# A convolution on quarters of the TensorE array, with halved statistics, in a hybrid of convolution, attention and mixture of experts

### What does this kernel compute?

```python
x = x + conv_block(group_norm(x, 32 groups), kernel)      # x: 32 images, 56 x 56 x 64
    # kernel * 1.001 / (|kernel| + 0.001), 3 x 3, SAME, then relu
t = x.reshape(32, 3136, 64)
t = t + attention(layer_norm(t), Wk, bk, Wq, bq, Wv, bv, Wr, br)
    # per image: flat = t.reshape(64, 3136); 8 heads of 8 channels;
    # K = softmax over positions, Q = softmax over a head's channels,
    # context = K V^T, att = context^T Q, out = Wr att + br
t = t + ffn(layer_norm(t), Wg, bg, W1, b1, W2, b2)
    # 8 experts, the two best per token, softmax of their two logits,
    # gelu(x W1[e] + b1[e]) W2[e] + b2[e], hidden size 256
```

### What was edited?

The third row of the convolution is no longer computed batch by batch. After the first two rows of an odd batch, the third rows of it and of the even batch before it are computed together, each on 64 partitions: the even batch on the lower half, the odd one on the upper, and the two images on the two column halves. The weights of the third row are therefore loaded on both halves. Statistics are taken of every second image row on each half of the partitions, and four small matmuls instead of two combine them, now over both halves. The zeros at the edges of `xpad` are written in turn 0 alone. The tokens of a pair are loaded in seven parts, each after its part of the buffer was read, instead of in one. All slots of the static order are new; among them `route_d` and `sorted` have a lag of one turn instead of two.

```diff
     ("cv", CONV_BATCHES, 0, dict(
-        pe=(57.29, 62.98, 82.72, 94.73, 103.22, 107.54, 129.95, 137.06,),
-        act=(64.53, 68.79, 87.6, 105.73, 108.1, 112.45, 142.5, 150.85,))),
-    ("tok", ((),), 0, dict(
-        sp=(140.16,))),
+        pe=(59.413, 67.228, 84.799, 88.45, 101.562, 104.689, 130.949, 135.156,),
+        act=(67.765, 68.45, 91.017, 91.13, 116.875, 117.255, 138.819, 138.839,))),
+    ("tok", BATCHES, 0, dict(
+        sp=(159.431, 160.56, 160.56, 160.56, 160.56, 162.031, 162.409,))),
...
-    ("route_d", ((),), 2, dict(
-        dve=(0.41,))),
+        dve=(149.777,))),
+    ("route_d", ((),), 1, dict(
+        dve=(159.63,))),
...
     ("ids", ((),), 1, dict(
-        pool=(109.03,))),
-    ("sorted", ((),), 2, dict(
-        pool=(2.8,))),
+        pool=(118.696,))),
+    ("sorted", ((),), 1, dict(
+        pool=(141.498,))),
...
-                if name == "tok" and not (isinstance(n, int) and n == 0):
-                    sp.wait_ge(*at("xn_act", n, 0))
+                if name == "tok" and n > 0:
+                    sp.wait_ge(*at("xn_act", n - 1, a[0] + 1))
                     sp.sem_inc(S["loading"], 1)
-                    load_tok(n)
...
+                weight(conv_raw[h, 3:6, :], conv[2].rearrange("x ci co -> ci x co"))
...
 
-            def load_tok(n):
-                src = xp[row(n)]
-                if not isinstance(n, int):
-                    src = src.rearrange("o i m -> (o i) m")
-                src = src.rearrange("i (p j c) -> (i p) j c", p=64, c=C)
-                sp.dma_start(x_tok[:, :, :], src).then_inc(S["x_loaded"], 16)
+            def load_tok(n, b):
+                js = slice(JB * b, JB * b + JB)
+                src = xp[n].rearrange("i (p j c) -> (i p) j c", p=64, c=C)
+                sp.dma_start(x_tok[:, js, :], src[:, js, :]).then_inc(S[f"x_loaded{b}"], 16)
...
-            const(pool.memset(pair_mean[:, :], 0.0))
-            const(pool.memset(pair_diff[:, :], 0.0))
-            for m, signs in ((pair_mean, (0.5, 0.5)), (pair_diff, (0.5, -0.5))):
-                for half in range(2):
-                    for u in range(2):
-                        v = m[64:128, 64 * half:64 * half + 64].rearrange("p (g u) -> p g u", u=2)
-                        const(pool.affine_select(out=v, in_=v, compare_op=ALU.not_equal, fill=signs[u], base=-u,
-                                                 pattern=[[-2, 32], [0, 2]], channel_multiplier=1))
-
+            const(pool.memset(part_sums[:, :, :], 0.0))
+            for m, signs in enumerate(((1, 1, 1, 1), (1, -1, 1, -1), (1, 1, -1, -1), (1, -1, -1, 1))):
+                for rows_of in range(2):
+                    for half in range(2):
+                        for u in range(2):
+                            v = part_sums[64 * rows_of:64 * rows_of + 64, m, 64 * half:64 * half + 64] \
+                                .rearrange("p (g u) -> p g u", u=2)
+                            const(pool.affine_select(out=v, in_=v, compare_op=ALU.not_equal,
+                                                     fill=0.25 * signs[2 * rows_of + u], base=-u,
+                                                     pattern=[[-2, 32], [0, 2]], channel_multiplier=1))
...
                 elif name == "gs":
                     pe.wait_ge(*at("gn_dve", n, 4))
-                    pe.matmul(dst[:, 0:4], pair_mean[:, :], gn[:, 0:4], start=True, stop=True)
-                    ins = pe.matmul(dst[:, 4:8], pair_diff[:, :], gn[:, 0:4], start=True, stop=True)
+                    for m in range(4):
+                        ins = pe.matmul(dst[:, 4 * m:4 * m + 4], part_sums[:, m, :], gn[:, 0:4], start=True, stop=True)
                 elif name == "cv":
                     b = a[0]
                     last_row = min(CROWS * b + CROWS, HW - 1)
                     pe.wait_ge(*at("norm_act", n, 1 + last_row // 14))
-                    for t in range(6):
-                        r0, dx = CROWS * b + t // 3, t % 3
+                    for dx in range(3):
                         for i in range(2):
-                            ins = pe.matmul(dst[64 * i:64 * i + 64, 0:CBL], conv_w[:, t, :],
-                                            xpad[:, i, r0:r0 + CROWS, dx:dx + HW], start=(t == 0), stop=(t == 5))
+                            pe.matmul(dst[64 * i:64 * i + 64, 0:CBL], conv_w[:, dx, :],
+                                      xpad[:, i, CROWS * b:CROWS * b + CROWS, dx:dx + HW], start=(dx == 0), stop=False)
+                    if b % 2 == 0:
+                        return
+
+                    for dx in range(3):
+                        for half in range(2):
+                            h = slice(64 * half, 64 * half + 64)
+                            r0 = CROWS * (b - 1 + half) + 2 - half
+                            for i in range(2):
+                                ins = pe.matmul(bank_of(n, name, b - 1 + half)[64 * i:64 * i + 64, 0:CBL], conv_w[h, 3 + dx, :],
+                                                xpad[h, i, r0:r0 + CROWS, dx:dx + HW], start=False, stop=(dx == 2))
+                            if dx == 2 and half == 0:
+                                ins.then_inc(S[f"pre_full{place(n, (name, b - 1))[0]}"], 1)
...
-                        for r in range(3 * k, min(3 * k + 3, NB)):
-                            ins = dve.bn_stats(bns[:, i, r, :], xpad[:, i, ROWS * r:ROWS * r + ROWS, 1:1 + HW])
+                        for r in ((0, 1), (2,), (3,))[k]:
+                            ins = dve.bn_stats(bns[:, i, r, :], xpad[:, i, 14 * r + 1:14 * r + 14:2, 1:1 + HW])
                         if k == 2:
                             ins.then_inc(S["gn_dve"], 1)
                     else:
-                        dve.memset(xpad[:, i, :, 0:1], 0.0)
-                        dve.memset(xpad[:, i, :, PADW - 1:PADW], 0.0)
+                        if n == 0:
+                            dve.memset(xpad[:, i, :, 0:1], 0.0)
+                            dve.memset(xpad[:, i, :, PADW - 1:PADW], 0.0)
+                            dve.memset(xpad[:, i, HW:PADH, 1:1 + HW], 0.0)
                         dve.wait_ge(*at("gn_dve", n, 2 * i + 1))
-                        dve.memset(xpad[:, i, HW:PADH, 1:1 + HW], 0.0)
...
-                    dve.tensor_copy(gn[:, 4:12], bank_of(n, name)[:, 0:8]) \
+                    dve.tensor_copy(gn[:, 4:20], bank_of(n, name)[:, 0:16]) \
                         .then_inc(pre_free(n, fill), 1)
                 elif name == "gs_end":
                     dve.wait_ge(*emptied(n, "gs"))
                     means = gn[:, 4:8].rearrange("p (i s) -> p i s", s=2)
-                    diffs = gn[:, 8:12].rearrange("p (i s) -> p i s", s=2)
-                    v = gn[:, 12:14]
+                    signed = gn[:, 8:20].rearrange("p (m i s) -> p i m s", m=3, i=2)[:, :, :, 0]
+                    v, sq = gn_v, gn_q[:, :, :]
...
-                    done(dve.tensor_tensor(v, diffs[:, :, 0], diffs[:, :, 0], ALU.mult))
+                    done(dve.tensor_tensor(sq, signed, signed, ALU.mult))
+                    done(dve.tensor_reduce(v, sq, AX.X, ALU.add))
                     done(dve.scalar_tensor_tensor(v, v, EPS, means[:, :, 1], ALU.add, ALU.add))
                     done(dve.tensor_scalar(v, v, -0.5, None, ALU.mult))
-                    rsqrt(done, v, gn[:, 14:16], gn[:, 18:20])
-                    done(dve.scalar_tensor_tensor(gn[:, 16:18], gn[:, 4:8:2], -1.0, gn[:, 14:16], ALU.mult, ALU.mult))
+                    rsqrt(done, v, gn_r, gn[:, 26:28])
+                    done(dve.scalar_tensor_tensor(gn_s, gn[:, 4:8:2], -1.0, gn_r, ALU.mult, ALU.mult))
                 elif name == "yt":
                     b = a[0]
                     dve.wait_ge(*filled(n, name, b))
-                    if b == 0:
-                        dve.wait_ge(*at("x_loaded", n, 16))
+                    dve.wait_ge(*at(f"x_loaded{b}", n, 16))
```

More of the change, by code:

```diff
@@ L97 @@
     ("clear", tuple((k,) for k in range(OPENED)), 0, dict(
-        sp=(0, 0, 17.24, 118.4, 121.84, 122.26, 122.68, 126.97, 127.07, 130.43, 131.23, 131.54, 131.8,))),
+        sp=(0, 15.157, 24.966, 25.007, 30.2, 43.774, 44.376, 48.076, 87.47, 120.917, 123.55, 132.759, 144.749,))),
     ("tx", GROUPS_OF_ROWS, 0, dict(
-        pe=(1.99, 6.42, 9.46, 9.62, 10.24, 10.34, 14.89, 23.93, 25.28, 25.61, 28.13, 31.41, 32.09, 33.21,),
-        act=(11.16, 11.28, 11.41, 12.17, 12.42, 13.82, 15.49, 27.34, 30.95, 32.05, 32.54, 34.07, 34.22, 35.54,))),
+        pe=(2.073, 7.609, 9.543, 10.31, 10.323, 14.162, 14.602, 18.935, 19.124, 24.553, 28.685, 31.918, 32.504,
+            32.862,),
@@ L102 @@
+        act=(9.758, 9.829, 10.04, 10.251, 10.896, 15.573, 16.073, 27.223, 29.563, 29.672, 33.064, 33.321,
+            33.524, 33.599,))),
     ("raw_free", ((0, 0), (0, 1), (1, 0), (1, 1)), 0, dict(
-        sp=(15.52, 15.8, 15.93, 46.62,))),
+        sp=(11.556, 13.357, 146.849, 151.378,))),
     ("stats", tuple((i, k) for i in range(2) for k in range(4)), 0, dict(
```

(159 more changed lines are left out.)

24 lines of the change are left out of this document (11 added, 13 removed), and 4 rows, old and new, of the table pool.

### What does the profiler show before the change?

How to read it: one execution, slowest core, us unless ns; L and a number is a source line. 1 busy time by engine, 2 the same in 40 slices (tenths; PEclk the granted TensorE clock), 3 DMA queues, 4 the chain that set the end, 5 groups by cost and what they waited for, 6 DMA issues and landing times.

```text
span 3029.2 us, 59798 instructions
## 1 busy us (share of the span) xinstructions
PE 2621.2 (87%) x19582; PEld 1461.8 (48%) x19582; DVE 2241.7 (74%) x5086; ACT 1870.6 (62%) x3378; POOL 1798.8 (59%) x1781
## 2 busy tenths in 40 slices
PE   3786786889999999999999999999999977659996
PEld 2454454545454545454555544454545443226664
DVE  3588888887878888787979797878888876324443
ACT  2254353456767677676766676767676755537774
POOL 0014354537575757575757667575757575767776
PEclk7897887989999999999999999999999997979998
DMA  7924142241625343443535252625352422236662
GB/s 152 220 97 113 47 111 79 88 141 54 179 77 167 90 153 105 138 122 124 134 100 157 87 155 58 184 63 166 91 159 76 135 71 64 83 105 183 174 165 72
DMA packets 358050, 358.84 MB, mean 118 GB/s; under 512 B 247403, under 2 KB 273142, under 8 KB 351920
## 3 DMA queue, kind: packets, MB, share of 16 engines
q1 hardware_dynamic: 305776, 276.21, 34.2%
q0 software_dynamic: 51968, 78.81, 7.8%
HBM read 268.47 MB, written 151.99 MB: 139 GB/s over the span
## 4 chain that ended last, share of the span: by engine, by line
DVE 33%; PE 31%; issue 13%; POOL 9%; ACT 9%; SPq 3%; DMA 1%; POOLq 0%; DVEq 0%; ACTq 0%
PE psum L1007 9%; POOL out L795 7%; PE psum L1097 3%; PE psum L1030 3%; ACT xpad L838 3%; PE psum L1076 2%; POOL rows L789 2%; PE psum L1060 2%; PE psum L1106 2%; DVE QT L1348 2%; ACT h_sb L914 1%; DVE lnv L1277 1%; PE psum L1022 1%; DVE y_w L1582 1%; ACT xpad L863 1%
## 5 line engine op out<-in xcount | busy, mean ns | idle before, releaser
L789 POOL DMA_INDIRECT rows<-R,place_at x784 | 797.9, 1018 | 394.6 <-issue 276.1
L795 POOL DMA_INDIRECT out<-o_sb,xb x624 | 648.0, 1039 | 436.0 <-DVE o_sb L1588 235.8
L1007 PE MATMUL psum<-xpad,conv_w 128*64 128x392 f32 x3072 | 535.7, 500 | 23.9 <-ACT xpad L838 23.6
L914 ACT ACTIVATE h_sb<-psum,wb 128x512 f32<-128x512 f32 x624 | 394.5, 684 | 178.9 <-PE psum L1097 163.1
L1007 PEld LDWEIGHTS psum<-xpad,conv_w 128*64 128x64 f32 x3072 | 218.5, 137 | 333.0 <-issue 332.4
L1097 PE MATMUL psum<-xts,wb 64*128 64x512 f32 x1248 | 360.9, 655 | 20.2 <-ACT h_sb L914 19.9
L1106 PE MATMUL psum<-h_sb,wb 128*64 128x512 f32 x1248 | 326.5, 619 | 23.5 <-ACT h_sb L914 18.2
L771 POOL TENSOR_TENSOR QT<-QT,q_sum 112x512 f32<-112x512 f32 x112 | 120.9, 1094 | 282.1 <-DVE q_sum L1535 281.6
L795 POOL DMA_INDIRECT out<-o_sb,xpad x216 | 219.8, 1018 | 83.8 <-issue 69.8
L1030 PE MATMUL psum<-WT,conv_y 128*112 128x256 f32 x896 | 226.8, 391 | 30.6 <-DVE QT L1510 23.1
L863 ACT COPY xpad<-psum 128x448 f32<-128x448 f32 x224 | 135.9, 650 | 135.7 <-PE psum L994 134.0
(11 more groups left out here) (223 smaller groups left out, 5214.3 us busy)
## 6 DMA issues: line engine op xcount, KB each, us to landing
rows<-rows SPq DMA_DIRECT2D x236, 264.0 KB, 7.6
xb<-rows SPq DMA_DIRECT2D x156, 264.0 KB, 2.8
wb<-w_of SPq DMA_DIRECT2D x156, 258.5 KB, 3.3
R<-w_of SPq DMA_DIRECT2D x108, 258.5 KB, 2.9
x_tok<-in_x SPq DMA_DIRECT2D x16, 1568.0 KB, 6.6
raw<-in_x SPq DMA_DIRECT2D x32, 448.0 KB
xpad<-rows SPq DMA_DIRECT2D x108, 132.0 KB
raw<-in_x SPq DMA_DIRECT2D x32, 440.0 KB
```

The costliest lines, as they stand in the source:

```text
L789: pool.indirect_dma_start(rows[:, :], bass.IndirectOffsetOnAxis(ap=place_at[:, j:j + 1], axis=0), R[:, j, :], None) \
L795: pool.indirect_dma_start(out_rows, bass.IndirectOffsetOnAxis(ap=block_rows[:, t, COL_ID:COL_ID + 1].bitcast(U32), axis=0), tokens[:, t, : ...
L914: act.activation(h_sb[:, e, q, :], psum[:, HB0 + e, :], ACT.Gelu, bias=w2b[:, i, e, 2 * C + q:2 * C + q + 1]).then_inc(S["h_ready"], 1)
L1007: ins = pe.matmul(dst[64 * i:64 * i + 64, 0:CBL], conv_w[:, t, :], xpad[:, i, r0:r0 + CROWS, dx:dx + HW], start=(t == 0), stop=(t == 5))
```

### How long did it take before?

| what | before |
|---|---|
| time, median of 3 | 3021.63 us (3019.34 to 3021.65) |
| the profiled execution, its time | 3030.93 us |
| its span | 3029.2 us |
| TensorE (PE) busy | 2621.2 us, 87% |
| VectorE (DVE) busy | 2241.7 us, 74% |
| ScalarE (ACT) busy | 1870.6 us, 62% |
| GpSimd (POOL) busy | 1798.8 us, 59% |
| mean granted TensorE clock | 0.946 |

### Did it help?

Change in run time: +0.65%.

| | before | after |
|---|---|---|
| time, median of 3 | 3021.63 us | 3045.46 us (3037.27 to 3045.72) |
| ratio | | 1.0065 (95%: 1.0051 to 1.0078) |
| the profiled execution, its time | 3030.93 us | 3037.27 us |
| its span | 3029.2 us | 3035.5 us |
| TensorE busy | 2621.2 us | 2546.9 us |

The profiled execution of after is the quickest of its three, that of before slower than all its timed ones, so the two profiles differ by 6 us where the medians differ by 24 (0.79%, a little above the interval of the ratio).

What follows compares the result with a forecast made beforehand. TensorE was taken to bound the middle turns. Of 7.5 us freed a turn, 6 us in eleven full turns (66) and 4 us in five early ones (20) come off: 3021.6 - 86 is about 2935 us, range 2875 to 2990.

Steps and rivals of the forecast that it cites:

- TensorE sets the pace: Middle turns: TensorE, busy 150.84 of 160 us at full clock, was taken to bound the turn; VectorE was busy 133.06.
- the quarters: Convolution's third rows, two batches side by side on TensorE: 2.05 us instead of 8.20 claimed at best, 7.5 us a turn net.
- VectorE's lighter load: Convolution statistics on VectorE: 8.5 us a turn becomes 4.3; shortens nothing alone, but keeps VectorE from becoming the limit.
- the rest of the change: Token load in parts and earlier sorting: said only to loosen waits, given nothing; other new slots had no term.
- 86 us of the quarters' time arrive: Whole run: 6 us saved in each of eleven full turns (66) and 4 us in each of five early ones (20).
- The way to slower that the prediction named: Convolution: third-row matmuls run only two at a time, banks held longer add perhaps 2 us a turn; 3050 us, slower 0.08.

### Why was the prediction wrong?

The prediction said that TensorE sets the pace of the middle turns, that the quarters take some 7.5 us of a turn off it and VectorE's lighter load keeps VectorE from becoming the limit, that the rest of the change is worth nothing, that 6 us arrive in each full turn (one with blocks of the experts) and 4 in each early one (without), and that the time falls to 2935 us. It came out at 3045.46, outside the range and on the other side.

- **The quarters save what was said.** A pair's third rows take 2.2 us instead of 4.1, the convolution 26.3 us of a turn instead of 33.2: 6.8 us freed where 7.5 were forecast. VectorE's statistics fell from 7.9 to 4.3 us busy a turn, where 8.5 to 4.3 was forecast.
- **The main cause, and the step that failed first: the rest of the change was put at nothing.** The prediction gave nothing to the loads in parts and the earlier sorting, and had no term for the other new slots. With the whole change except the quarters (new slots, halved statistics, loads in parts, zeros written once, but the third row batch by batch) the kernel took 3090 us, 67 more than the kernel before; a full turn took 166.0 us instead of 161.6. With the quarters it took 3045, so they give back 45 of the 67. The two halves of the change don't simply add up, though: with the quarters on the old slots (one batch moved beside its partner) the kernel took 3098 us, 75 more than before. So each half loses without the other, and 67 less 45 is one way of dividing the outcome.
- **The second step that failed: 86 us of the quarters' time arrive.** Measured were 45, in the new order: 3.9 us in a full turn and 2.3 in an early one. That TensorE's time is the turn's was read off 150.84 busy us of 160, and off 4.10 us of the chain of waits taken eight times. But the chain of the kernel before holds five of the eight batches, 20.4 us of a turn. In one turn's lines (start us, us, what) L1007 is the convolution, a batch in x24:

```profile
1349.59 4.17 PE psum L1007 x24
...
1370.29 4.10 PE psum L1007 x24
...
1382.01 4.10 PE psum L1007 x24
...
1390.27 8.05 PE psum L1007 x48
```

Five eighths of 6.8 us are 4.3, an estimate near the 3.9. And a chain that passes through the convolution says only that nothing is longer, not how much shorter the next one is. In the kernel before, taking work off one of the two busiest engines alone gains nothing: without the third row (16.5 us of a turn) it took 3073 us, and with 11.5 us a turn cut off VectorE's sums 3028.

- **Part of TensorE's freed time waits for VectorE, above all in the early turns.** With VectorE's sums cut by 11.5 us a turn, the changed kernel fell by 60 us to 2986, its early turns from 137.0 to 126.9 us, while the kernel before, with the same cut, stayed at 3028. So the change pays, 42 us, once VectorE has less to do. As the kernel stands, of the 68 us that the convolution gave up in ten turns, TensorE's idle time took 47.
- **The way to slower that the prediction named came near by luck.** It gave 3050 us, for quarters that run two at a time and banks that are held longer. The quarters ran four at a time (2.2 us a pair). The banks did show on the old slots, where TensorE waited 23 us in ten turns for a bank of the convolution that ScalarE had still to empty, but no run prices them alone.
- **TensorE's clock takes back part of what it sheds.** With more idle time between matmuls the granted clock fell from 1.00 to 0.98 in the middle turns (58 us at half clock in 1600, 3.4 before). With the third row left out of the kernel before it was 0.95, and its full turns were longer the more time they had at half clock; by that relation, an estimate, the same turns at full clock would take 160.1 us instead of the 165.1 measured and the 161.6 of before. In the changed kernel the clock is the smaller part: two full turns that stayed at full clock, with extra matmuls in TensorE's waits, took 160.2 us where the mean without these is 162.1, so some 19 us in ten turns, an estimate.
- **What stays open.** Full turns of 160 to 161 us remained as a floor with 8.8 us less on TensorE (and extra matmuls in its waits), with 11.5 us less on VectorE, and with both cuts (shortest 160.5, 159.4 and 160.7 us). Followed back through the releasers from one routing scan to the next, the changed kernel's chain holds 51 to 52 us of GpSimd's transfers and products in three of the ten full turns and 78 to 94 us of TensorE in the other seven; with VectorE's sums cut, it holds 49 to 55 us of GpSimd in eight of ten, and that of the kernel before none in any. TensorE's wait for GpSimd's product grew with that cut from 8 to 23 us in ten turns. That GpSimd sets this floor is therefore likely, but no run took work off GpSimd. How the 67 us divide among the new slots and the small changes wasn't tried either.

### What carries over to other kernels?

When four engines run in fixed orders and each is over 65% busy, the busiest one's saved time is worth at most the distance to the next chain; before forecasting from busy shares, ask which chain comes second, and test it by taking work off another engine. An order made for new durations has to be timed with the old computation too: here the new slots, with a few small changes, cost 67 us where the computation gave back 45. And less work for TensorE can mean a lower granted clock for what is left: read it beside every time.

### What did the runs show of the hardware?

Leaving out work on TensorE slowed a kernel: 3022 to 3073 us with half of the convolution gone, the mean granted clock falling from 0.946 to 0.900. In the changed kernel's middle turns the clock stood at half for 58 of 1600 us; no wait of TensorE there was over 2.7 us, but all its idle time together was 137 us, where it had been 90.

VectorE's centring of the second layer norm, one of its instructions with two inputs, can take more than three times its time. Its durations (min/median/max ns) before:

```profile
L1273 DVE SCALAR_TENSOR_TENSOR keys<-lnv,x_tok x112: 560/615/1153, 177.8 to 2520.5; 128x448 f32<-128x448 f32 x112
```

and after:

```profile
L1293 DVE SCALAR_TENSOR_TENSOR keys<-lnv,x_tok x112: 609/624/2083, 174.9 to 2535.3; 128x448 f32<-128x448 f32 x112
```

Of the 112, 21 took over 750 ns after and 3 before. Every one of these 24 overlapped one of GpSimd's products of the softmax (1.09 us each) and ended 0.48 to 0.49 us after it; the longest, 2083 ns, had begun 0.50 us ahead of its product. The new order puts the two together more often. Four others before took 561 ns while the product that they overlapped took 1.33 us. The Trainium skill, "SBUF — State Buffer", section "SBUF: two separate sides", has VectorE and GpSimd share a port pair that one of them holds for a whole instruction. The trace agrees: in all 28 overlaps of over 0.1 us one of the two took longer than its median.
